# Column tiles by query half and head in cross-attention, and v's and q's raw weights loaded by expert

## The edit

In cross-attention a column tile now holds one head and one half of the queries: eight matmuls of 256 queries for each group in place of four of 512, and the two halves of the keys are added by accumulation in PSUM. The bank then has 256 columns that matter, ScalarE evicts those, `turn_back` is two plain transposes, `add_halves` and its semaphore go, and VectorE writes the heads with two multiplies of half the size.

At the start, v's and q's raw weights are loaded one expert at a time, between the stores of the context's keys and values. v is copied to its high part within the context's steps, q after v's first product. The order of the first two tiles becomes k, v, k, v, q, q. The 36 idle-filling matmuls ahead of q's first product and the 8 ahead of the first `turn_rotated` go.

```diff
-SEQ = [(c_, t_) for t_ in range(T) for c_ in ("k", "q", "v")]
+SEQ = [(c_, t_) for t_ in range(2) for c_ in ("k", "v")] + [("q", t_) for t_ in range(2)]
+SEQ += [(c_, t_) for t_ in range(2, T) for c_ in ("k", "q", "v")]
...
-        hi_at = {"k": area_d, "v": area_a + 16 * KB, "q": area_a + 32 * KB, "dense": area_d}
+        hi_at = {"k": area_d, "v": area_a + 32 * KB, "q": area_a + 16 * KB, "dense": area_d}
...
             def turn_rotated(c, t):
-                if m == 0:
-                    acc = claim(pe, ("rotT", c, t), (W0, W1)[m % 2])
-                    keep_busy(pe, acc, 8, 3 * P)
-                    pe.wait_ge(rotated, m + 1)
-                else: ...
+                pe.wait_ge(rotated, m + 1)
+                acc = claim(pe, ("rotT", c, t), (W0, W1)[m % 2])
...
             for n, (c, t) in enumerate(SEQ):
-                if (c, t) == ("q", 0):
-                    wait_emptied(pe, ("kT", B * M // L - 1, 1))
-                    wait_emptied(pe, ("actT", "in", 2))
-                    keep_busy(pe, banks[A1], 36, 3 * P)
...
                             # values, group r of unit u
-                            for j in range(2):
-                                for h in range(2):
-                                    block_no = 2 * (r + TB * h) + j
-                                    mm = pe.matmul(acc[(2 * j + h) * 32:(2 * j + h + 1) * 32, :],
-                                                   vs[:, block_no * 32:(block_no + 1) * 32],
-                                                   cross_prob(u, 2 * r + j, h), start=(r == 0), stop=(r == TB - 1))
+                            for h in range(2):
+                                for a in range(2):
+                                    for j in range(2):
+                                        block_no = 2 * (r + TB * h) + j
+                                        mm = pe.matmul(acc[(2 * a + j) * 32:(2 * a + j + 1) * 32, 0:L // 2],
+                                                       vs[:, block_no * 32:(block_no + 1) * 32],
+                                                       cross_prob(u, 2 * r + j, h)[:, a * L // 2:(a + 1) * L // 2],
+                                                       start=(r == 0 and h == 0), stop=(r == TB - 1 and h == 1))
...
                             # turn_back
-                            for i in range(TB):
-                                mm = pe.matmul(acc[:, i * 64:(i + 1) * 64], pv_out[:, u % 2, i * P:(i + 1) * P],
-                                               add_halves[:, :, :].rearrange("p j d -> p (j d)"), start=True, stop=True)
+                            for i in range(2):
+                                mm = pe.transpose(acc[:, i * P:(i + 1) * P], pv_out[:, u % 2, i * P:(i + 1) * P], ident[:, :])
...
             # ScalarE
+                elif what == "cv" and u in (6, 7):
+                    act.wait_ge((first_raw_in["v"], raw_in[1])[u - 6], 16)
+                    for i in range(KH):
+                        copy_high("v", (u - 6) * KH + i)
             act.wait_ge(masks_ready, 1)
-            act.wait_ge(raw_in[1], 32)
-            wait_used(act, ("cv", B * MT // 2 - 2), ("cv", B * MT // 2 - 1))
-            wait_filled(act, ("kT", B * M // L - 1, KC - 1))
-            for i in range(KH):
-                copy_high("v", i)
-            act.wait_ge(raw_in[2], 32)
-            for i in range(KH):
-                copy_high("q", i)
...
+                if c == "v" and t == 0:   # in the loop over SEQ, after the eviction
+                    wait_used(act, ("cv", B * MT // 2 - 2), ("cv", B * MT // 2 - 1))
+                    wait_filled(act, ("kT", B * M // L - 1, KC - 1))
+                    for e in range(2):
+                        act.wait_ge((first_raw_in["q"], raw_in[2])[e], 16)
+                        for i in range(KH):
+                            copy_high("q", e * KH + i)
...
-                free(act.activation(pv_out[:, u % 2, :], acc[:, :], ACT.Copy), (kind, "PV", u))
+                cols = slice(0, L if kind == "self" else L // 2)
+                free(act.activation(pv_out[:, u % 2, cols], acc[:, cols], ACT.Copy), (kind, "PV", u))
...
             # SyncE: load_cut(c, e) loads one expert; v's first is still issued ahead of the stores
+                if n == 0:
+                    load_cut("v", 1)
+                elif n == 1:
+                    wait_used(sp, ("ctxT", 2), ("ctxT", 3))
+                    load_cut("q", 0)
+                elif n == 2:
                     wait_used(sp, ("ctxT", B * MT // 2 - 2), ("ctxT", B * MT // 2 - 1))
-                    load_cut("q")
+                    load_cut("q", 1)
```

More of the change, by code:

```diff
@@ L286, in xattn_kernel @@
         probs = sb_at("probs", [P, 4, 2, L], F32, area_b)
-        add_halves = sb_at("add_halves", [P, 2, 2 * CHD], F32, rot_at)
         cprobs = [sb_at(f"cprobs{i}", [P, n, L], F32, at)
@@ L408, in xattn_kernel @@
         raw_in = [sem(f"raw_in{i}") for i in range(3)]
+        first_raw_in = {c: sem(f"first_raw_in_{c}") for c in ("v", "q")}
         weights_ready = [sem(f"weights_ready{i}") for i in range(3)]
@@ L433, in xattn_kernel @@
         quads_done = sem("quads_done")
-        halves_ready = sem("halves_ready")
         heads_done = sem("heads_done")
@@ L563, in xattn_kernel @@
         BY_VECTOR = ff_cuts[len(FS) + 1:]
-        ROTATED = [(c, t) for t in range(T) for c in ("k", "q")]
+        ROTATED = [(c, t) for c, t in SEQ if c != "v"]
         CROSS_ITEMS = ("scores", "max_rows", "probs", "values", "turn_back", "context")
@@ L587, in xattn_kernel @@
             uses[s] += 1
-        raw_count, loaded = {}, [16 * 2 * KH, 16 * 2]
+        raw_count, loaded = {}, [16 * 2 * KH, 16]
         for e, f in ff_cuts:
@@ L765, in turn_rotated @@
                 m = ROTATED.index((c, t))
-                if m == 0:
-                    acc = claim(pe, ("rotT", c, t), (W0, W1)[m % 2])
-                    keep_busy(pe, acc, 8, 3 * P)
-                    pe.wait_ge(rotated, m + 1)
-                else:
-                    pe.wait_ge(rotated, m + 1)
-                    acc = claim(pe, ("rotT", c, t), (W0, W1)[m % 2])
+                pe.wait_ge(rotated, m + 1)
+                acc = claim(pe, ("rotT", c, t), (W0, W1)[m % 2])
                 for k in range(KH):
@@ L1017, in _ @@
                     between(*item)
-            pe.wait_ge(halves_ready, 1)
             attend_cross()
@@ L1333, in _ @@
                     squares("in", t + TB, None)
-                if c == "k" and t == 0:
-                    for i in range(KH, 2 * KH):
-                        copy_high("v", i)
                 evict(c, t)
@@ L1341, in _ @@
                     act_hi(("actT", "in", t + 2), t + 2)
-                if c == "q" and t == 0:
-                    for i in range(KH, 2 * KH):
-                        copy_high("q", i)
+                if c == "v" and t == 0:
[5 more added lines that the diff above has]
+                            copy_high("q", e * KH + i)
             act.wait_ge(vision_counted, 1)
@@ L1680, in add_expert, with first_low @@
                         free_skipped(dve, product)
-            for c in ("v", "q"):
+            def first_low(c):
                 at = cut_at[c][0]
@@ L1687, in _ @@
                     dve.tensor_tensor(lo, raw, hi.bitcast(F32), ALU.subtract).then_inc(weights_ready[at], 1)
+            first_low("v")
             for c, t in SEQ:
@@ L1703, in _ @@
                 if c == "v":
+                    if t == 0:
+                        first_low("q")
                     continue
@@ L1802, in attend_cross @@
                                     wait_filled(dve, ("cross", "ctxT", 0, i))
[L1803 to L1808, removed]
+                            v4 = acc[:, 0:2 * P].rearrange("p (i s d) -> p i s d", i=2, s=4)
+                            inv = inv_den[:, u % 2, :, :].rearrange("p i j -> p (i j)").rearrange("p (i s) -> p i s", i=2)
+                            link(dve.reciprocal(inv, v4[:, :, :, CHD]))
+                            for a in range(2):
+                                dst = cheads_out[:, 2 * a:2 * a + 2, 2 * pair * CHD:(2 * pair + 2) * CHD]
+                                ins = dve.tensor_tensor(dst.rearrange("p i (j d) -> p i j d", j=2), v4[:, :, 2 * a:2 * a + 2, 0:CHD],
+                                                        inv[:, :, 2 * a:2 * a + 2].unsqueeze(3).to_broadcast([P, 2, 2, CHD]), ALU.mult)
+                            ins.then_inc(heads_done, 1)
                             dve.wait_ge(heads_done, UNITS + u + 1)
@@ L2040, in _ @@
                     .then_inc(rot_ready, 16)
+            take_rest("k", range(KH, 2 * KH))
             wait_used(pool, ("kT", B * M // L - 1, KC - 1), ("cv", B * MT // 2 - 1))
             pool.memset(v_tile[:, :, :, HD:64], 1.0).then_inc(consts_ready, 1)
-            take_rest("k", range(KH, 2 * KH))
+            wait_weights(pool, "v", KH)
+            take_rest("v", range(KH, 2 * KH))
             def set_ones(slots):
```

(17 more changed lines are left out.)

## What the kernel has to compute

```python
# x: (2, 512, 512), ctx: (2, 1024, 256); 16 heads, float32 throughout
x = rms_norm(hidden, ln_in_w)
mixed = where(vm, x @ v_qkv, x @ l_qkv)          # vm: the token is a vision token
q, k, v = split(mixed, 3); q, k = rotary(q, k)
hidden = residual + where(vm, causal_sdpa(q, k, v) @ v_dense, ... @ l_dense)
cq = heads(rms_norm(hidden, ln_cross_w) @ cq_w, 16, 16)
ck, cv = split(ctx @ ckv_w, 2)                   # 16 heads of 16 features
scores = cq @ ck.T / 4
hidden = hidden + (softmax(scores) @ cv) @ cdense_w
# then a gated MLP per expert (silu(gate) * up @ down), and a second stage:
# attention to a memory made of the context, a gate, a last rms_norm
```

## Where the time went without the edit

| | |
|---|---|
| median of 3 runs | 985.42 us (982.87 to 989.37) |
| the profiled execution's own time | 991.72 us |
| its span | 989.8 us |
| PE busy | 908.9 us (92%) |
| DVE busy | 529.4 us (53%) |
| ACT busy | 413.8 us (42%) |
| POOL busy | 177.6 us (18%) |

### Profiler output for the unedited kernel

One profiled execution on the slowest core, in us unless ns is written; L12 is line 12 of the kernel. 1 busy time (PEld: TensorE's weight loads), 2 busy tenths in 40 slices (PEclk: granted clock), 3 DMA queues, 4 the chain that ended last, 5 costly groups with the idle time before them and its releaser, 6 DMA issues.

```text
span 989.8 us, 13505 instructions
## 1 busy us (share of the span) xinstructions
PE 908.9 (92%) x4823; PEld 634.8 (64%) x4823; DVE 529.4 (53%) x935; ACT 413.8 (42%) x812; POOL 177.6 (18%) x190
## 2 busy tenths in 40 slices
PE   6679999899999999999999899999999988989996
PEld 5567886555557743444443378888887787867774
DVE  4346456557734498888887062222223465644543
ACT  3344231444553237777777543222212243533331
POOL 2348433005231100005000022212111200000000
PEclk9889999899999999999999689999999999989999
DMA  9853395976542344655210050102011233010000
GB/s 320 291 190 107 108 263 161 214 183 162 123 126 54 92 90 99 129 123 105 68 21 2 2 191 1 56 1 96 1 60 37 97 118 111 4 43 11 22 22 33
DMA packets 90738, 97.39 MB, mean 98 GB/s; under 512 B 22936, under 2 KB 61668, under 8 KB 90660
## 3 DMA queue, kind: packets, MB, share of 16 engines
q1 hardware_dynamic: 88688, 93.74, 34.0%
q10 hardware_dynamic: 1844, 2.50, 0.9%
q0 software_dynamic: 128, 0.10, 0.0%
HBM read 70.76 MB, written 25.17 MB: 97 GB/s over the span
## 4 chain that ended last, share of the span: by engine, by line
PE 57%; DVE 7%; ACT 6%; issue 2%; POOL 0%; ACTq 0%; DVEq 0%; POOLq 0%
PE acc L991 7%; PE pair L676 6%; PE pair L677 6%; PE pair L678 6%; PE acc L676 6%; PE acc L678 5%; PE acc L677 5%; PE work L975 3%; ACT cprobs L1439 3%; PE pair L964 2%; PE acc L975 2%; PE work L1005 1%; PE acc L870 1%; ACT xs L1370 1%; DVE row_max L1791 1%
## 5 line engine op out<-in xcount | busy, mean ns | idle before, releaser
L1791 DVE TENSOR_REDUCE row_max<-pair 128x1 f32<-128x1024 f32 x128 | 153.2, 1220 | 20.9 <-PE pair L964 18.8
L1439 ACT ACTIVATE cprobs<-work 128x512 f32<-128x512 f32 x174 | 98.5, 602 | 36.0 <-PE work L975 35.2
L676 PE MATMUL pair<-actT_hi,ff_hi 128*128 128x512 f32 (+3 forms) x264 | 94.7, 359 | 4.5 <-issue 2.7
L677 PE MATMUL pair<-actT_lo,ff_hi 128*128 128x512 f32 (+3 forms) x264 | 94.3, 357 | 0.0
L678 PE MATMUL pair<-actT_hi,ff_lo 128*128 128x512 f32 (+3 forms) x264 | 94.2, 357 | 0.0
L964 PE MATMUL pair<-k_cross,q_cross 48*128 48x512 f32 x256 | 75.6, 455 | 2.1 <-DVE row_max L1791 1.7
L1511 ACT ACTIVATE silu_t<-pair 128x512 f32<-128x512 f32 (+3 forms) x33 | 17.3, 525 | 142.4 <-PE pair L678 142.3
L1391 ACT ACTIVATE probs<-pair 128x512 f32<-128x512 f32 (+3 forms) x128 | 49.3, 437 | 63.6 <-PE pair L858 59.4
L1893 DVE TENSOR_TENSOR hid_t<-pair,silu_t 128x512 f32<-128x512 f32 (+3 forms) x33 | 19.9, 602 | 99.3 <-ACT silu_t L1511 99.3
L991 PE MATMUL acc<-cprobs,v_cross 128*32 128x512 f32 x512 | 71.7, 633 | 0.8 <-ACT cprobs L1439 0.8
L975 PE MATMUL work<-q_cross,k_cross 50*128 50x512 f32 x174 | 69.5, 445 | 1.5 <-ACT cprobs L1439 0.7
(11 more groups left out here) (338 smaller groups left out, 2043.0 us busy)
## 6 DMA issues: line engine op xcount, KB each, us to landing
q_self<-q_scr SPq DMA_DIRECT2D x48, 128.0 KB, 3.1
k_self<-k_scr SPq DMA_DIRECT2D x48, 128.0 KB, 3.3
cv_scr<-cv_tile SPq DMA_DIRECT2D x8, 512.0 KB, 8.9
v_scr<-v_tile SPq DMA_DIRECT2D x8, 512.0 KB, 3.5
v_self<-v_scr SPq DMA_DIRECT2D x16, 256.0 KB, 4.0
k_cross<-ck_scr SPq DMA_DIRECT2D x32, 128.0 KB, 2.8
v_cross<-cv_scr SPq DMA_DIRECT2D x16, 256.0 KB, 3.8
q_cross<-cq_scr SPq DMA_DIRECT2D x32, 128.0 KB, 3.9
```

Source lines behind the costliest of these rows:

```text
L676: pe.matmul(acc, s_hi, m_hi, start=first, stop=False)
L677: pe.matmul(acc, s_hi, m_lo, start=False, stop=False)
L1439: free(act.activation(cross_prob(u, m, h), acc[:, :], ACT.Exp, scale=scale), ("cross", "T", u, m, h))
L1791: free(dve.tensor_reduce(row_max[:, u % 2, j, i:i + 1], acc[:, :, :].rearrange("p a b -> p (a b)"), AX, ALU.max, negate=True), product)
```

## On the chip

The edit saved 1.2% of the run time.

The changed kernel takes 974.37 us (971.42 to 976.04, 4 runs), the kernel before 987.39 us (982.87 to 990.48, 4 runs): ratio 0.9875, 95% interval 0.983 to 0.992, so about 12.3 us less. The two profiled executions differ by more, 989.8 and 969.5 us of span, 20.3 us.

A forecast was written before the change was run, and what follows sets the result against it. The prediction took TensorE to bound both stages, the start and cross-attention. Its terms summed as 985.4 - 7 - 7 = 971.4 us; it predicted 971.5 us, with a range of 959 to 984 us.

The forecast's parts named there:

- its two terms: Savings forecast in two stages: 7 us off at the start and 7 us off in cross-attention.
- doubts that were too high: In cross-attention: part of the saving hidden behind ScalarE's exponentials, and 4.5 us of growth over 64 groups of values.
- At the start, 6.9 us of filler and wait should go, since v and the next k are ready in that gap: Between k's first products and q's first one, the new order replaces 6.41 us of filler and 0.48 us of wait.
- the clock as a danger: At the start, TensorE's clock can stay lower without the filler; no size given.
- the loads between the stores: At the start, loads placed between stores should shorten TensorE's 4.70 us wait for staging; no size given.
- The term of 7 us: The start's forecast saving, reckoned from 6.9 us of filler and wait that should go.
- The turn back at about 0.4 us: In each cross-attention unit, two transposes replace four float32 matmuls and take about 0.4 us, before 1.10.
- The eviction at 0.35 us: In each cross-attention unit, an eviction of half the width takes about 0.35 us in place of 0.60.
- Part of it won't show, since ScalarE needs 16 exponentials a unit: In cross-attention, ScalarE's 16 times 0.602 us of some 12.3 us a unit hides part of the 15 us saving.
- A group of values grows by about 0.07 us: In cross-attention, weights switch twice as often in each column tile; if each shows a little, 4.5 us over 64 groups.
- the strongest way to the other side: In the values, weight loads wait for draining: 1.3 us a group for 0.99, 20 us over 64, kernel about 990 us.
- net term for cross-attention, 7 us: Cross-attention's saving of 0.95 us a unit, 15 us over 16 units, cut to 7 us for hidden savings and growing groups.

## Looking back

### Why the prediction was right

The forecast was 14 us less than 985.4, at 971.5 us with a range of 959 to 984; measured are 12.3 us less, at 974.37. The total was right, in part by luck: one of its two terms had the wrong mechanism, and in the other doubts that were too high stood in for a loss that it didn't name.

**The main cause** of the gain is two separate things. In cross-attention, two transposes leave 0.44 us on TensorE where four float32 matmuls left 1.10, once in each of 16 units. At the start, the second megabyte of v's and of q's weights is issued behind stores of the context's keys and values, not ahead of them: ScalarE gets its staging buffers back 4.3 us earlier after the first of them and 5.8 us earlier at the end, and the first k product starts 5.8 us earlier, after a wait of TensorE's of 3.76 us in place of 4.70. Cross-attention's edits alone gave ratio 0.993 (6.9 us, 3 to 10.8), the start's alone 0.9922 (7.7 us, 3.8 to 11.8); the sum, 14.6 us, lies within the whole change's interval (7.9 to 16.8 us, from 0.8 to 1.7% of 987.4). The traces give 4.8 us up to the first turn back and 7.5 to 8.5 us from there to the last one, at like clock at the end. Which of the two is larger isn't settled.

**"At the start, 6.9 us of filler and wait should go, since v and the next k are ready in that gap": this step failed.** They weren't ready. The first k product started 5.8 us earlier, but from it to the third tile's k product the new order took 29.85 us, the old one 28.86: after the filler came out, TensorE waited 4.13 us for v's low part and 3.23 us for a rotation that stood behind GpSimd's low part of q, and its clock fell to 1.2 GHz for v's first product (granted clock 0.50 from 60 to 64 us, 12 matmuls in 5.02 us, where the new order's next product took 2.80). The prediction named the clock as a danger; in the kernel before, q's first product, behind the filler, ran at full clock (12 matmuls in 2.90 us). The filler had filled a gap that other engines' work made. What paid was what the prediction named only in passing, the loads between the stores: placed so alone, with the old order and the filler kept, the third tile's k product started at 80.81 us against 80.92 in the whole change and 85.72 before. With them alone the kernel took 982.57 us, with the whole of the start's part 982.11, against 989.96. The term of 7 us was met within the noise, by another part of the change than the one that it was reckoned from: that is luck.

**The turn back at about 0.4 us**: 0.44, right. **The eviction at 0.35 us**, that is 0.25 us less a unit: it took 0.39, but is worth only 0.1 us a unit (with it wide again the distance from one unit to the next went from 11.57 to 11.66 us); the rest of it doesn't lie on the chain.

**"Part of it won't show, since ScalarE needs 16 exponentials a unit"**: hardly. All of the turn back's saving showed in the distance from one unit to the next: 1.10, 0.71 and 0.44 us of turn back gave 12.22, 11.83 and 11.57 us a unit. ScalarE's 16 times 0.60 us stayed below that.

**"A group of values grows by about 0.07 us"**: it stayed at 1.00 us with twice the weight loads. With it, the strongest way to the other side (1.3 us a group) fell too; its 990 us doesn't come out of the prediction's terms either, as 985.4 less 7 at the start, less 15, with 20 on top is 983. The prediction's net term for cross-attention, 7 us, agrees with the 6.9 us that the edits alone gave, but not by its parts. It took 15 us of saving and two doubts, 4.5 us for the groups and a part hidden behind ScalarE. Measured are 0.75 us a unit, which is 12 us over 16 units, no cost of the groups, and a loss that it didn't name: at the switch of batches, from the seventh to the ninth turn back, TensorE waits longer for VectorE's maxima (1.31 us, before 0.34), its clock falls (0.83 from 460 to 470 us in place of 1.00), and the two units take 28.7 us, before 27.9, where two steady steps less would leave some 26. So from the first turn back to the last 7.5 to 8.5 us are won and not 12. In four traces with a turn back of 1.10 us the clock stayed full there, in four with one of 0.44 or 0.71 us it fell; that the shorter units are its cause isn't shown further, as no run changed that stretch alone.

**The 20.3 us between the two traces** are not the change's size. Up to the first turn back of cross-attention 4.8 us are won, from there to the last 15.0, and behind it 0.5. Of the 15.0, some 6.5 us is a clock dip at the end in the trace of before (187.7 us from the first to the last turn back, where the same cross-attention code took 181.2 without the dip).

### What to carry to other kernels

Turn float32 data with a transpose, not with a matmul on a selection matrix, even where the matmul adds something on the way: let PSUM's accumulation do the adding. When a loop's steady step gets shorter, look for the one step in which another engine has more to do: there TensorE may wait longer than it did, and its clock may fall. Before you count a filler as a saving, look at which engine the gap behind it waits for; if that engine's work isn't moved, the gap stays and the clock may fall in it. Where stores free a staging buffer, look at what bulk loads are issued ahead of them on the same queue, and move the loads that aren't needed next behind them.

### What the runs showed of the hardware

**Float32 records.** A float32 matmul leaves two records with two weight loads here, a float32 transpose one: two matmuls of 128 columns took 0.71 us as four records, two transposes 0.44 as two. Halving the columns of the matmuls didn't help: eight records of 64 columns took 1.10 us. The Trainium skill (TensorE: Matmul & The Clock Gate, Terms) says that trn2's loads and matmuls have a transpose mode, "4× faster for FP32". By that, the trace agrees in direction and not in size: the whole step got shorter by a factor of 1.6, and here the measurement decides.

**Weight loads of column tiles.** From the timeline of the kernel after, one group of values and its weight loads:

```profile
388.25 0.59 PEld L983 LDWEIGHTS acc<-cprobs,v_cross 128*32 128x32 f32 x16 [0.28 <-issue]
388.25 1.07 PE L983 MATMUL acc<-cprobs,v_cross 128*32 128x256 f32 x16
```

Sixteen loads of 128x32 within one group, all of them on the same 128 rows, cost it nothing beside eight. The Trainium skill (TensorE: Matmul & The Clock Gate, Part 3, The mechanism) has loads overlap matmuls in flight only where the row group differs, and also names, in the same section, the background weight buffer as a way by which a load is pulled ahead. By the first of these alone, the group should have grown; the measured 1.00 us before and after decides against it here, and agrees with the second.

**One queue.** ScalarE's first wait for a staging store shrank from 8.67 to 5.09 us with one load of a megabyte moved from ahead of the stores to behind them; with nothing changed but the loads' places it was 6.10 us, in a second trace with the old places 9.55. The Trainium skill (DMA: Bandwidth & Descriptors, Queues, rings and completion order) says that each DMA engine consumes descriptors in ring order, though a later one may finish its write first; by that, a store's descriptors are taken up behind those of the load issued before it, and the trace agrees.

**The granted clock goes with the scatter.** Of 30 runs of the kernel before, one took 982.31 us at a mean granted clock of 0.982, another 995.97 us at 0.965, and over all of them the time grows as the clock falls (correlation -0.96). One dip in a stretch where TensorE is about 85% busy (8.41 of 10 us just before it) costs 6.6 us (23.9 against 17.3 us in the same code), about as much as either half of this change: one pair of whole times can't price it, where the distance of two like instructions in a full-clock stretch can. Which stretch dips differs between executions.
